# Expert weights of a mixture-of-experts layer: one row of 12288 in place of rows of 8192 and 4096

**Profile.** The page is one execution under the profiler, slowest core; times in us unless marked ns, Lnnn a source line. Parts: engine busy times, 40 slices in busy tenths (PEclk is TensorE's granted clock), DMA queues, the critical chain, the costliest instruction groups (busy, mean ns, idle before and its releaser), DMA issues.

```text
span 2195.8 us, 33023 instructions; the slowest of 8 cores (2162.4 to 2195.8 us)
## 1 busy us (share of the span) xinstructions
PE 1729.1 (79%) x9469; PEld 827.0 (38%) x9469; DVE 956.5 (44%) x1676; ACT 954.4 (43%) x1093; POOL 560.2 (26%) x589
## 2 busy tenths in 40 slices
PE   1668788877878788954766999999999999975552
PEld 1323333333333333422333454455454545532121
DVE  4664636365463632520851242222222322214676
ACT  3757878787777879513121222222222222220000
POOL 6000000000000000101003444445444444416452
PEclk8789999999999999976988999999999999997776
DMA  8899999999999999999996788787888886479997
GB/s 212 201 107 115 107 114 108 112 111 112 111 111 110 111 111 215 166 154 147 142 243 218 253 270 288 239 298 256 290 287 278 283 285 203 130 231 311 326 327 264
DMA packets 112304, 436.79 MB, mean 199 GB/s; under 512 B 39824, under 2 KB 40208, under 8 KB 100560
## 3 DMA queue, kind: packets, MB, share of 16 engines
q0 software_dynamic: 74960, 296.42, 71.8%
q1 hardware_dynamic: 37184, 138.26, 18.1%
HBM read 749.43 MB, written 196.61 MB: 431 GB/s over the span
## 4 chain that ended last, share of the span: by engine, by line
PE 49%; DMA 15%; DVE 13%; ACT 9%; issue 8%; DVEq 2%; another core or an unknown queue 2%; ACTq 1%; POOL 1%; SPq 0%; POOLq 0%
PE pbB L703 10%; PE pbB L709 9%; PE pbS L685 9%; ACT pT L813 7%; PE pbS L468 6%; PE pbB L483 6%; DMA xnrows<-xn 5%; DMA cb<-ys,posu 4%; PE pbt L666 3%; DVE cb L1308 3%; PE pbt L436 3%; DMA xg<-xnrows,idxx 3%; DMA xs<-xp 2%; DVE kmx L968 1%
## 5 line engine op out<-in xcount | busy, mean ns | idle before, releaser
L813 ACT ACTIVATE pT<-pbS 128x1024 bf16<-128x1024 f32 x544 | 533.6, 1021 | 84.9 <-PE pbS L468 78.3
L483 PE MATMUL pbB<-pT,V 128*128 128x512 bf16 (+3 forms) x1280 | 338.5, 355 | 29.4 <-DVE pT L1024 19.2
L892 ACT ACTIVATE ysb<-pbS 128x1024 f32<-128x1024 f32 x127 | 129.9, 1023 | 424.6 <-PE pbS L685 399.0
L1282 DVE TENSOR_TENSOR hmb<-pbB,hss 128x512 bf16<-128x512 f32 x127 | 87.9, 692 | 408.0 <-PE pbB L709 238.2
L703 PE MATMUL pbB<-wbytes,xT 128*128 x1016 | 244.6, 384 | 20.6 <-DVE xT L1273 9.7
L685 PE MATMUL pbS<-wbytes,hTb 128*128 x1016 | 240.1, 379 | 1.3 <-ACT ysb L892 0.9
L709 PE MATMUL pbB<-wbytes,xT 128*128 x1016 | 240.3, 380 | 0.0
L1403 POOL DMA_INDIRECT wbytes<-wdbf,idxw x126 | 125.3, 994 | 320.3 <-PE pbS L685 296.3
L1348 POOL DMA_DIRECT2D wgbf<-wallg x26 | 13.1, 502 | 720.5 <-DMA wdbf<-walld 665.8
L483 PEld LDWEIGHTS pbB<-pT,V 128*128 128x128 bf16 x1280 | 118.9, 99 | 147.6 <-issue 63.8
L899 ACT ACTIVATE hss<-pbB 128x512 bf16<-128x512 f32 x127 | 75.8, 597 | 204.4 <-PE pbB L703 156.9
(11 more groups left out here) (210 smaller groups left out, 2182.0 us busy)
## 6 DMA issues: line engine op xcount, KB each, us to landing
ys<-ysb SPq DMA_DIRECT2D x127, 512.0 KB
wgbf<-wallg POOLq DMA_DIRECT2D x26, 2048.0 KB, 47.3
wdbf<-walld POOLq DMA_DIRECT2D x26, 1024.0 KB, 56.6
xs<-xp SPq DMA_DIRECT2D x32, 512.0 KB, 6.1
wgbf<-wallg POOLq DMA_DIRECT2D x24, 512.0 KB, 41.9
xst<-xp SPq DMA_DIRECT2D x16, 512.0 KB, 31.9
yout<-xst SPq DMA_DIRECT2D x16, 512.0 KB, 45.7
cb<-yout SPq DMA_DIRECT2D x16, 512.0 KB
```

The lines of the kernel that those rows point to most:

```text
L483: ins = TEN.matmul(pY[:, h * 512 + q0:h * 512 + q0 + w], V_P[hp % 2][:, kt * 192 + h * 64:kt * 192 + h * 64 + 128], pT[:, (s % 4) * 1024 + ...
L813: SCA.activation(out=pT[:, (s % 4) * 1024:(s % 4 + 1) * 1024], in_=pS[:, (s % 2) * 1024:(s % 2 + 1) * 1024], func=AF.Exp).then_inc(e_done, 1)
L892: SCA.activation(out=ysb[:, (i % 2) * 1024:(i % 2 + 1) * 1024], in_=pbS[:, (i % 2) * 1024:(i % 2 + 1) * 1024], func=AF.Copy).then_inc(b_y, 1)
```

**Timings so far.**

| what | value |
|---|---|
| time, median of 3 (lowest, highest) | 2276.87 us (2218.14, 2293.25) |
| profiled execution: its own time | 2197.87 us |
| profiled execution: span of the slowest core | 2195.8 us |
| PE busy | 1729.1 us, 79% |
| POOL (GpSimd) busy | 560.2 us, 26% |
| gate matmuls L703, idle before | 20.6 us, DVE xT 9.7 of it |
| up matmuls L709, idle before | 0.0 us |
| down matmuls L685, idle before | 1.3 us |
| gather of gate and up rows L1395 | x126, 989 ns each |
| gather of down rows L1403 | x126, 994 ns each |
| casts wgbf<-wallg, wdbf<-walld | x26 each, 47.3 and 56.6 us to landing |
| q0 (software queue) | 296.42 MB, 71.8% of 16 DMA engines |

**Task.**

```python
x = x + attn(layernorm(x))          # x: 4 x 4096 x 1024, 16 heads of 64, causal, low-rank K and V
x = x + ffn(layernorm(x))
# ffn: H = 1024, 32 experts with I = 512, top 6, and a shared expert of 1024
gu = einsum('th,eih->tei', x, gate_up_proj)
gate, up = split(gu, 2)
y = einsum('tei,ehi->teh', silu(gate) * up, down_proj)
out = einsum('teh,te->th', y, combine) + shared_out
```

**Patch.** The two DRAM tensors of expert weights, in float32 and in bfloat16, become one each, with rows of 12288 (gate and up 8192, then down 4096). Each cast and each gather is one DMA in place of two, and the two semaphores of a slot become one, for which the matmul engine waits ahead of gate. In the loop the joined gather stands behind `b_down >= i`, and behind the token gather.

```diff
@@ -95,13 +95,11 @@
     d_wkvu = din("wkvu", [128, 2048])
     d_wout = din("wout", [DM, DM])
     d_wrT = din("wrT", [DM, 32])
-    d_wallg = din("wallg", [4096, 8192])
-    d_walld = din("walld", [4096, 4096])
+    d_wall = din("wall", [4096, WROW])
     d_wshr = din("wshr", [128, 24576])
     d_tab = din("tabs", [128, 344])
     d_tri2 = din("trilow", [128, 256], BF16)
-    d_wg = nc.dram_tensor("wgbf", [4096, 8192], BF16, kind="Internal").ap()
-    d_wd = nc.dram_tensor("wdbf", [4096, 4096], BF16, kind="Internal").ap()
+    d_wbf = nc.dram_tensor("wbf", [4096, WROW], BF16, kind="Internal").ap()
     d_ws = nc.dram_tensor("wshbf", [128, 24576], BF16, kind="Internal").ap()
     d_xt = nc.dram_tensor("xtail", [128, 8192], BF16, kind="Internal").ap()
     d_xn = nc.dram_tensor("xnrows", [NT, DM], BF16, kind="Internal").ap()
@@ -243,8 +241,7 @@
     x1_out = [sem(f"x1_out{g}") for g in range(3)]
     ws_out, xt_out = sem("ws_out"), sem("xt_out")
     l_in = [sem(f"l_in{i}") for i in range(4)]
-    gath_g = [sem(f"gathg{s}") for s in range(NSLOT)]
-    gath_d = [sem(f"gathd{s}") for s in range(NSLOT)]
+    gath = [sem(f"gath{s}") for s in range(NSLOT)]
     xg_in = [sem(f"xg_in{s}") for s in range(4)]
     b_tp, b_xT, b_gate, b_up = sem("b_tp"), sem("b_xT"), sem("b_gate"), sem("b_up")
     b_silu, b_mul, b_ht, b_hT = sem("b_silu"), sem("b_mul"), sem("b_ht"), sem("b_hT")
@@ -675,7 +672,6 @@
             return slot_cols(reg)
 
         def block_down(i):
-            TEN.wait_ge(gath_d[i % NSLOT], 16 * (i // NSLOT + 1))
             TEN.wait_ge(b_hT, i + 1)
             if i >= 2:
                 TEN.wait_ge(b_y, i - 1)
@@ -692,7 +688,7 @@
         block_tp(0)
         for i in range(NBLK):
             TEN.reg_load(wbase[i % 2], slott[0:1, i:i + 1])
-            TEN.wait_ge(gath_g[i % NSLOT], 16 * (i // NSLOT + 1))
+            TEN.wait_ge(gath[i % NSLOT], 16 * (i // NSLOT + 1))
             TEN.wait_ge(b_xT, i + 1)
             if i == 0:
                 TEN.wait_ge(s_add, 16 * NFRONT // 2)
@@ -1344,12 +1340,9 @@
 
         def precast(e):
             if e >= 2:
-                GPS.wait_ge(pre[e % 2], 32 * (e // 2))
-            GPS.dma_start(out=d_wg[e * 128:(e + 1) * 128, :].rearrange("p (a n) -> (p a) n", n=2048),
-                          in_=d_wallg[e * 128:(e + 1) * 128, :].rearrange("p (a n) -> (p a) n", n=2048)
-                          ).then_inc(pre[e % 2], 16)
-            GPS.dma_start(out=d_wd[e * 128:(e + 1) * 128, :].rearrange("p (a n) -> (p a) n", n=2048),
-                          in_=d_walld[e * 128:(e + 1) * 128, :].rearrange("p (a n) -> (p a) n", n=2048)
+                GPS.wait_ge(pre[e % 2], 16 * (e // 2))
+            GPS.dma_start(out=d_wbf[e * 128:(e + 1) * 128, :].rearrange("p (a n) -> (p a) n", n=2048),
+                          in_=d_wall[e * 128:(e + 1) * 128, :].rearrange("p (a n) -> (p a) n", n=2048)
                           ).then_inc(pre[e % 2], 16)
 
         for e in range(26):
@@ -1363,12 +1356,9 @@
             GPS.dma_start(out=wgu[:, j * 8192:(j + 1) * 8192],
                           in_=d_wshr[:, j * 8192:(j + 1) * 8192], max_dma_last_dim=8192).then_inc(wsh_in[j], 16)
         def precast_sliced(e):
-            for c in range(4):
-                GPS.dma_start(out=d_wg[e * 128:(e + 1) * 128, c * 2048:(c + 1) * 2048],
-                              in_=d_wallg[e * 128:(e + 1) * 128, c * 2048:(c + 1) * 2048]).then_inc(pre_s[e % 2], 16)
-            for c in range(2):
-                GPS.dma_start(out=d_wd[e * 128:(e + 1) * 128, c * 2048:(c + 1) * 2048],
-                              in_=d_walld[e * 128:(e + 1) * 128, c * 2048:(c + 1) * 2048]).then_inc(pre_s[e % 2], 16)
+            for c in range(6):
+                GPS.dma_start(out=d_wbf[e * 128:(e + 1) * 128, c * 2048:(c + 1) * 2048],
+                              in_=d_wall[e * 128:(e + 1) * 128, c * 2048:(c + 1) * 2048]).then_inc(pre_s[e % 2], 16)
 
         GPS.wait_ge(av_done, NIT)
         GPS.wait_ge(yt_done, 32)
@@ -1381,30 +1371,22 @@
 
         def cast_done(e):
             if e < 26:
-                GPS.wait_ge(pre[e % 2], 32 * (e // 2 + 1))
+                GPS.wait_ge(pre[e % 2], 16 * (e // 2 + 1))
             else:
                 GPS.wait_ge(pre_s[e % 2], 96 * ((e - 26) // 2 + 1))
 
         last_row = GPS.to_reg(32 * 128 - 1)
         last_tok = GPS.to_reg(NT - 1)
 
-        def gather_g(j):
+        def gather_w(j):
             s = j % NSLOT
             if j < 32:
                 cast_done(j)
             GPS.indirect_dma_start(
-                out=wsl[:, s * WROW:s * WROW + 8192], out_offset=None,
-                in_=d_wg[0:min(j + 1, 32) * 128, :],
+                out=wsl[:, s * WROW:(s + 1) * WROW], out_offset=None,
+                in_=d_wbf[0:min(j + 1, 32) * 128, :],
                 in_offset=bass.IndirectOffsetOnAxis(ap=idxw[:, j:j + 1], axis=0),
-                bounds_check=last_row, oob_is_err=False).then_inc(gath_g[s], 16)
-
-        def gather_d(j):
-            s = j % NSLOT
-            GPS.indirect_dma_start(
-                out=wsl[:, s * WROW + 8192:(s + 1) * WROW], out_offset=None,
-                in_=d_wd[0:min(j + 1, 32) * 128, :],
-                in_offset=bass.IndirectOffsetOnAxis(ap=idxw[:, j:j + 1], axis=0),
-                bounds_check=last_row, oob_is_err=False).then_inc(gath_d[s], 16)
+                bounds_check=last_row, oob_is_err=False).then_inc(gath[s], 16)
 
         def gather_x(i):
             GPS.indirect_dma_start(
@@ -1416,39 +1398,31 @@
             GPS.wait_ge(xn_out[g], 64)
         GPS.wait_ge(x1_out[0], 96)
         cast_done(0)
-        GPS.dma_start(out=wsl[:, 0:8192], in_=d_wg[0:128, :]).then_inc(gath_g[0], 16)
-        GPS.dma_start(out=wsl[:, 8192:WROW], in_=d_wd[0:128, :]).then_inc(gath_d[0], 16)
+        GPS.dma_start(out=wsl[:, 0:WROW], in_=d_wbf[0:128, :]).then_inc(gath[0], 16)
         GPS.wait_ge(r_list, 1)
         for i in range(4):
             gather_x(i)
         GPS.wait_ge(r_tab, 1)
         for j in (1, 2):
             GPS.wait_ge(x1_out[j], (96, 96, 64)[j])
-            gather_g(j)
-            gather_d(j)
-        gather_g(3)
-        gather_d(3)
+            gather_w(j)
+        gather_w(3)
         GPS.wait_ge(s_up, 8 * NFRONT)
         GPS.wait_ge(ws_out, 48)
         GPS.wait_ge(xt_out, 16)
-        gather_g(4)
-        gather_d(4)
-        gather_g(5)
-        gather_d(5)
+        gather_w(4)
+        gather_w(5)
         GPS.wait_ge(s_down, 8 * NFRONT)
-        gather_g(6)
-        gather_d(6)
+        gather_w(6)
         for i in (4, 5, 6):
             GPS.wait_ge(b_tp, i - 3)
             gather_x(i)
         for i in range(4, NBLK):
             if i + 3 < NBLK:
-                GPS.wait_ge(b_up, i)
-                gather_g(i + 3)
                 GPS.wait_ge(b_tp, i)
                 gather_x(i + 3)
                 GPS.wait_ge(b_down, i)
-                gather_d(i + 3)
+                gather_w(i + 3)
         GPS.wait_ge(b_down, NBLK)
         GPS.wait_ge(y_out[0], 16 * 64)
         GPS.wait_ge(y_out[1], 16 * 63)
```

More of the change, by code:

```diff
@@ L1507, in _host_inputs @@
         "ebias": c(np.tile(np.asarray(L0_ffn_e_score_bias, np.float32)[None, :], (128, 1))),
-        "wallg": np.concatenate([_rows(gu[e].T) for e in range(32)], axis=0),
-        "walld": np.concatenate([_rows(dn[e].T) for e in range(32)], axis=0),
+        "wall": np.concatenate([np.concatenate([_rows(gu[e].T), _rows(dn[e].T)], axis=1) for e in range(32)], axis=0),
         "wshr": np.concatenate([_rows(np.asarray(w, np.float32).T) for w in
```

**After the run.** Slower: a run takes 6.4% more time than it did.

The changed kernel takes 2364.51 us, median of 4 runs (2358.96 to 2372.27); the kernel before, run again beside it, 2252.41 us (2218.14 to 2293.25). The ratio is 1.064, 95% interval [1.057, 1.070]: slower by 6.4%. The profiled execution took 2358.96 us, its slowest core (6) a span of 2357.9 us.

The account below looks back on a forecast made before the run. The prediction took the matmul engine to set the pace in the expert loop, with joined gathers landing after gate wants them. It added about 90 us of waits to 2277 us, other terms about zero: 2365 us, range 2270 to 2445 us.

Parts of the forecast that it names:

- The lead: Expert loop: from the issue at the down gather's place to the gate matmuls needing the joined gather, 11.7 us.
- The landing: Joined gather: an expert's 3.1 MB need 14.4 us at about 350 less 134 GB/s, plus about 2 us for descriptors and starting.
- the burst said to end at 1445 us: Rate check in the trace before: one load's burst, 1425 to 1445 us, leaves 3.3 MB after background, one expert.
- 31 loads with waits of 3.5 us: Expert loop: about 31 loads over roughly 680 us, each making gate wait perhaps 3.5 us, 109 us in all.
- cut to 90 us: Gate waits in the loop: 109 us lowered to 90 us, since some loads would meet an idle queue.
- The sum: Whole kernel: 2277 us before plus about 90 us of gate waits, predicted as 2365 us.
- The merged cast: Weight cast: it carries the same bytes, still two experts deep, so its effect is about zero.
- The saved descriptor work: GpSimd in the loop: 1 us a block saved, but GpSimd waits anyway, so about zero.
- The strongest way to the other side: Joined gather: background yields, longer rows land in 11 us before gate, time near 2270 us; within 2% was given 0.22.

**Why the prediction was right in direction and mechanism, and which terms were off.**

The main cause of the slowdown, 6.4% or some 140 us: the joined gather of an expert's weights is issued only behind the down matmuls, where the down half alone was issued before, and the gate matmuls need all of it 11.0 us later. It takes 14.3 us to land. That gave 30 waits, 113.7 us in the mean of 8 cores, and slow matmuls behind most of them, another 46 us. With no tensor, cast or gather joined, but both gathers issued at that point and gate waiting for both, the kernel took 2364.6 us, 7.4% more than before on the same chip. With only the late issue it lost 2.1%, with only the joint wait 0.5% (interval 0.0 to 1.1%), and with the joined tensor and cast but two gathers at their old places it lost nothing (ratio 0.999, interval 0.995 to 1.002).

- **The lead, forecast as 11.7 us.** The time from the issue of the joined gather to the gate matmuls that need it. Measured 11.0 us: an undisturbed block takes 5.85 us and not the 6.2 us that was read off the whole loop, and the gather went out 5.15 us ahead of the gate matmuls of the block in between, not 5.5. Right.
- **The landing, forecast as 14.4 us for 3.1 MB at 350 less 134 GB/s, and about 2 us more.** Measured 14.3 us from issue to landing for the load shown; the 30 loads in the slowest core's chain took 13.0 to 16.6 us, 14.8 in the mean. Right within 2 us, and a little long. The check of these rates was weaker than it looked: the burst said to end at 1445 us runs on at 298 and 378 GB/s to 1455 us, so that its 3.3 MB came out as one expert's weights was partly luck. The Trainium skill, in "DMA: Bandwidth & Descriptors", section "Anatomy of one DMA", gives a fit of about 2.0 us and the bytes over 436 GB/s for a DMA issued from GpSimd. Worked out from that page, an estimate for 3.1 MB is 9.1 us, well inside the lead; the measurement here, 14.3 us, decides, and it was taken beside the stores of results and the gathers of tokens.
- **31 loads with waits of 3.5 us, 109 us.** Measured 30 waits of 3.8 us, 113.7 us. Right. That it was then cut to 90 us, because some loads would meet an idle queue, was wrong as it was argued: nearly every load was late. What did come off is something else: before, the engine stood idle for 20.1 us of the loop in small waits, and most of that went into the new waits. Its idle time grew by 96.8 us.
- **The clock was left out of the sum.** This is the term that was missing, 46 us. Behind the wait shown the granted clock falls to 0.50, the 1.2 GHz level: in the windows around it, it is 0.73 over 4 us and then 0.84. Gate and up groups that take 1.89 us each at the full clock take 2.66 and 2.85 us there. The loop grew from 766.6 to 909.2 us, by 96.8 us of idle time and by 45.7 us of busy time (746.6 to 792.3 us) with the same matmuls. Slow matmuls followed 198 of the 239 waits on the 8 cores. The Trainium skill, in "TensorE: Matmul & The Clock Gate", section "HAM oscillation", tells of a matmul kernel whose waits for a DMA made every next pass start throttled. By that rule the price of a wait is the wait and a stretch of slow matmuls behind it; the trace agrees for five waits in six, with 0.50 granted and 46 us on 114 us of waits. With two thirds of the row moved the waits were of 1.0 us in the mean, and slow matmuls followed only 11 of 148.
- **The sum, 2277 plus about 90.** The predicted time was 2365 us and 2364.51 us were measured, but two errors cancel, which is luck. The start, 2277 us, was a median in which two of three runs were high; the kernel before took 2218 to 2228 us in its lower two runs of four, and 2204.5 us in the median of 20 runs beside the experiments. And the addition of 90 us was too small: 6.4% of about 2220 us is 142 us.
- **The merged cast at zero.** Right: 0.999 [0.995, 1.002] with it alone.
- **The saved descriptor work at zero.** It is worth something where the gather is on the path: with two late gathers the second goes out 1.3 us after the first, and the loop took 938.1 us, against 910.0 us with one joined gather. That is 28 us over about 30 loads, 0.9 us each. That this is the reason was not tested by itself.
- **The strongest way to the other side, that the background yields and the row lands in 11 us.** It did not: the quickest of the 30 loads took 13.0 us.

What stays open: why the kernel that moves two thirds of the row is 0.5% faster than the one before in spite of 19 us of waits. Its loop is not shorter (771.8 against 766.6 us). In the runs behind its ratio the mean span of cores 4 to 7 fell from 2191.6 to 2181.0 us and that of cores 0 to 3 rose from 2172.1 to 2178.1 us; no run shows what evens them out.

**What to carry to other kernels.**

Joining two transfers gives the joined one the later of the two issue points and the earlier of the two deadlines. Write down both leads before joining, and compare them with the landing time that the trace shows under load; here the halves had 16.3 and 21.5 us before, and the joined gather 11.0 us, into which 2.1 MB nearly fitted (19 us of waits and no time lost) and 3.1 MB did not. That a queue is busy for only 80% of the time is no sign of slack at the moment when one transfer is needed. Waits of 3.8 us on the matmul engine cost about 1.4 times their length here (114 us of waits and 46 us of slow matmuls), since the clock fell behind most of them; behind waits of 1.0 us the engine's busy time did not grow (745.8 against 746.6 us before).

**What the runs showed of the hardware that was not expected.**

- A small gather comes late behind a large one on the same queue. With the weights issued late but awaited separately, a gather of tokens (256 KB) took 15.3 us from issue to landing behind 3 MB of weights, and on that core 27 us of waits on tokens stand in the loop, in 18 waits.
- A row pitch of 24576 bytes in DRAM in place of 16384 and 8192 made no difference that shows, in the casts (loop start at 1168.8 against 1166.6 us) or in the gathers (no waits of gate on weights).
- One wait can halve the granted clock even where the matmul engine had been busy without a gap for two blocks before it: 1.00 in 1412 to 1424 us, and 0.50 in 1426 to 1428 us, after 3.5 us of idleness. Not every wait did: 41 of the 239 waits of the changed kernel left the gate and up matmuls behind them at full speed.
